# The filter's first product in two row halves, and fewer, wider transfers and register loads in a graph network kernel

### What is the reference?

```python
def reference(...):
    h = relu(layernorm(x))
    # continuous-filter layer
    hl = h @ W_lin.T
    basis = exp(-coef * (edge_weight[:, None] - centers) ** 2)      # 50 centers
    ef = (softplus(basis @ Wf1 + bf1) - log 2) @ Wf2 + bf2
    agg = segment_sum(hl[src] * ef, dst, 50000)
    x = x + (softplus(agg @ Wm1 + bm1) - log 2) @ Wm2 + bm2
    # mean-of-neighbours layer
    h = relu(layernorm(x))
    out = h @ W_self.T + b_self
    neigh = h[dst] @ W_neigh.T + b_neigh
    agg = segment_sum(neigh, src, 50000)
    return x + out + agg / clip(count(src), 1, None)[:, None]
```

### What was edited?

The first product of the filter becomes two matmuls of 256 columns, one on rows 0 to 49 and one on rows 64 to 113 of the basis, so that both halves of the partitions hold the same quad and not two quads. Its result and that of the projection share banks 0 and 1. Edge weights and keys come for two quads in one transfer of 128 different rows, from arrays laid out so on the host. Both kinds of row numbers lie in one row and are loaded to registers once a step; waits implied by others are dropped. Several temporaries of the softplus are folded into one buffer each, and ScalarE waits for a message before its clamp.

```diff
-        first_row = sb("first_row", [1, TILES], i32)
-        start_row = sb("start_row", [1, QUADS * QT], i32)
+        row_numbers = sb("row_numbers", [1, QUADS + BEHIND, 2 * QT], i32)
...
-        def row_values(row, at, n, high):
+        def row_values(at, n):
 
             return nc.values_load_multi_w_load_instructions(
-                row[0:1, bass.ds(at, n)], engines=[mybir.EngineType.SP], min_val=0, max_val=high,
+                row_numbers[:].rearrange("o k e -> o (k e)")[0:1, bass.ds(at, n)], engines=[mybir.EngineType.SP], min_val=0, max_val=ROWS,
...
-                pool.dma_start(start_row[0:1, :], off_dram.unsqueeze(0)).then_inc(starts_in, 16)
+                pool.dma_start(row_numbers[:, 0:QUADS, 0:QT], off_dram.rearrange("(o k e) -> o k e", o=1, e=QT)).then_inc(starts_in, 16)
...
-        efs, clampu, ln_out, neu, nlu, distance = efb, absu, lu, posu, msg, junk[:].rearrange("p t c -> p (t c)")
+        efs, clampu, eu, ln_out, distance = efb, absu, absu, absu, junk[:].rearrange("p t c -> p (t c)")
...
-                dst_keys = st("dst_keys", [P, 2, 2 * P], i32)
+                dst_keys = st("dst_keys", [P, 2, 2, 2 * P], i32)
...
+                neu, nlu = nclamp, nclamp
...
-                u_ps, turn_ps, proj_ps, filt_ps, _, _, nu_ps, node_ps = bank
+                _, _, turn_ps, filt_ps, _, _, nu_ps, node_ps = bank
+                u_ps, proj_ps = psum[:, 0:2, 0:2 * P], psum[:, 0:2, 2 * P:4 * P]
                 self_ps = mlp_ps = neigh_ps = node_ps
                 agg_at, rows_at = 0, 2 * P
+
+                def halves(t):
+
+                    return t[:].rearrange("p (h n) -> p h n", h=2)
+
+                def tile_of_halves(ps, t):
+
+                    return ps[:, t // 2, t % 2 * P:t % 2 * P + P]
...
-                        for half in range(2):
-                            sp.dma_start(ew[64 * half:64 * half + 64, 0, :], ins["ew_pairs"][2 * j + half, :].partition_broadcast(64)).then_inc(ew_loaded, 16)
+                        sp.dma_start(ew[:, 0, :], ins["ew_wide"][j, :, :]).then_inc(ew_loaded, 16)
...
-                    def load_windows(j, par):
-
-                        for p in range(2):
-                            up_to = j + AHEAD if p != par else j + AHEAD - 1
-                            if isinstance(up_to, int):
-                                up_to = min(up_to, QUADS - 2 + p)
-                            sp.wait_ge(msg_stored[p], half_count(up_to, p, 16))
+                    def rows_stored(stored, q, par):
+
+                        if at_first(q, 1):
+                            sp.wait_ge(stored[par], half_count(q, par, 16))
                             hold(sp, sp_passed)
+                        if there(q + AHEAD):
+                            sp.wait_ge(stored[1 - par], half_count(q + AHEAD, 1 - par, 16))
+                            hold(sp, sp_passed)
+
+                    def load_windows(j, par, starts_of):
+
+                        rows_stored(msg_stored, j, par)
                         if not at_first(j, 2):
                             sp.wait_ge(n_agg, j - 1)
                             hold(sp, sp_passed)
-                        starts_of = row_values(start_row, 4 * j, QT, ROWS)
                         for k, start in enumerate(starts_of):
                             sp.dma_start(win[half_of(k), par, k // 2, :, :].rearrange("p w c -> p (w c)"),
                                          msg_dram[bass.ds(start, SPAN), :].rearrange("(p w) c -> p (w c)", p=HALF)).then_inc(win_loaded[par], 16)
 
-                    def load_keys(q, par):
-                        if not at_first(q, 2):
-                            sp.wait_ge(x_hot, q - 1)
+                    def load_keys(q, j, slot):
+                        if not at_first(q, 4):
+                            sp.wait_ge(x_hot, q - 2)
                             hold(sp, sp_passed)
-                        for h in range(2):
-                            sp.dma_start(dst_keys[half_of(h), par, :], ins["dst_halves"][q, h, :].partition_broadcast(HALF)).then_inc(x_keys[par], 16)
-
-                    def load_hidden(q, par):
-
-                        for p in range(2):
-                            up_to = q + AHEAD if p != par else q + AHEAD - 1
-                            if isinstance(up_to, int):
-                                up_to = min(up_to, QUADS - 2 + p)
-                            sp.wait_ge(h1_stored[p], half_count(up_to, p, 16))
-                            hold(sp, sp_passed)
+                        sp.dma_start(dst_keys[:, slot, :, :].rearrange("p q e -> p (q e)"), ins["dst_wide"][j, :, :]).then_inc(x_keys[slot], 16)
+
+                    def load_hidden(q, par, firsts_of):
+
+                        rows_stored(h1_stored, q, par)
                         if not at_first(q, 2):
                             sp.wait_ge(x_sum, q - 1)
                             hold(sp, sp_passed)
-                        firsts_of = row_values(first_row, 4 * q, QT, ROWS - 1)
                         for t, first in enumerate(firsts_of):
                             sp.dma_start(hwin[half_of(t), par, t // 2, :, :].rearrange("p w c -> p (w c)"),
                                          h1_dram[bass.ds(first, SPAN), :].rearrange("(p w) c -> p (w c)", p=HALF)).then_inc(x_win[par], 16)
@@ -821,12 +822,16 @@
                             store_y(s - 11, odd)
                         if even == 0 and there(s):
                             load_ew(pair)
-                        if there(s - 6):
-                            load_windows(s - 6, even)
-                        if there(s - 11):
-                            load_keys(s - 11, odd)
-                        if there(s - 12):
-                            load_hidden(s - 12, even)
+                        blocks, tiles = there(s - 6), there(s - 6 - BEHIND)
+                        if blocks or tiles:
+                            at = 0 if blocks else QT
+                            numbers = row_values(2 * QT * (s - 6) + at, QT * (blocks + tiles))
+                        if blocks:
+                            load_windows(s - 6, even, numbers[0:QT])
+                        if even == 1 and there(s - 11):
+                            load_keys(s - 11, pair - 5, 1 - slot)
+                        if tiles:
+                            load_hidden(s - 6 - BEHIND, even, numbers[-QT:])
...
+                        nc.vector.tensor_tensor(msgw[:, par, :, 0:C].rearrange("p (h t) c -> p h t c", h=2), proj_ps.rearrange("p h (t c) -> p h t c", t=2),
+                                                efs[:].rearrange("p (h t c) -> p h t c", h=2, t=2), ALU.mult).then_inc(e_msg, 1)
...
+                    def edge_hots(q, par, slot):
+
+                        dve.wait_ge(x_keys[slot], 4 * (q - 2 * slot - par) + 16)
...
+                            soften(s - 1, u_ps, bf1_low, halves(ln_out), halves(su), e_softln, e_filter, e_soft)
...
-                            clamp(s - 1, u_ps[:], bf1_top, clampu[:], e_u, e_clamp)
+                            if there(s - 3):
+                                act.wait_ge(e_msg, s - 3 + 1)
+                            clamp(s - 1, u_ps, bf1_top, halves(clampu), e_u, e_clamp)
...
                         wait_used(pe, e_soft, q, 1)
-                        at = BASIS_AT[par]
-                        nc.tensor.matmul(u_ps[:], wf1[at:at + BASIS, :], basis[at:at + BASIS, slot, :], start=True, stop=True).then_inc(e_u, 1)
+                        for half, at in enumerate(BASIS_AT):
+                            last = nc.tensor.matmul(u_ps[:, half, :], wf1[at:at + BASIS, :], basis[at:at + BASIS, slot, 2 * P * par:2 * P * par + 2 * P],
+                                                    start=True, stop=True)
+                        last.then_inc(e_u, 1)
+
+                    def project(q):
+
+                        pe.wait_ge(e_hT, q + 1)
+                        wait_used(pe, e_msg, q, 1)
+                        for t in range(QT):
+                            last = nc.tensor.matmul(tile_of_halves(proj_ps, t), hT[:, t * P:(t + 1) * P], wlin[:], start=True, stop=True)
+                        last.then_inc(e_proj, 1)
...
-                            product(s - 2, proj_ps, hT, wlin, None, e_hT, e_msg, e_proj)
+                            if there(s - 1) and not there(s):
+                                pe.wait_ge(e_soft, s - 1 + 1)
+                            project(s - 2)
...
-        "dst_halves": dst_pad.reshape(QUADS, 2, 2, P).transpose(0, 2, 1, 3).reshape(QUADS, 2, 2 * P),
+        "dst_wide": np.repeat(dst_pad.reshape(QUADS // 2, 2, 2, 2, P).transpose(0, 3, 1, 2, 4).reshape(QUADS // 2, 2, QROWS), HALF, axis=1),
...
-        "ew_pairs": ew_pad.reshape(QUADS, P, QT).transpose(0, 2, 1).reshape(QUADS, QROWS),
+        "ew_wide": np.repeat(ew_pad.reshape(QUADS // 2, 2, P, 2, QT // 2).transpose(0, 3, 1, 4, 2).reshape(QUADS // 2, 2, QROWS), HALF, axis=1),
```

More of the change, by code:

```diff
@@ L30 @@
 LAG = 14
+BEHIND = 6
 BIN = 2 * P
@@ L393, in _ @@
```

(23 more changed lines are left out.)

### What does the profiler show before the change?

How to read it: one execution, slowest core, us unless ns; L and a number is a source line. 1 busy time by engine, 2 the same in 40 slices (tenths; PEclk the granted TensorE clock), 3 DMA queues, 4 the chain that set the end, 5 groups by cost and what they waited for, 6 DMA issues and landing times. The chain is left out here.

```text
span 1672.1 us, 50551 instructions
## 1 busy us (share of the span) xinstructions
PE 1507.7 (90%) x14320; PEld 1175.6 (70%) x14320; DVE 1348.4 (81%) x4347; ACT 1049.0 (63%) x2373; POOL 1049.6 (63%) x932
## 2 busy tenths in 40 slices
PE   3467799999999999999999999999999875999997
PEld 1123467777777777777777777877778665888886
DVE  7856678788888888888888888888888745999996
ACT  5244577777777777777777777777776412444443
POOL 5622236666666666766667677767774354777776
PEclk9678799999999999999999999999999977999999
DMA  8554257777777777877777777777676645999997
GB/s 206 121 133 115 77 150 222 209 220 219 219 221 225 219 225 213 226 217 225 215 227 214 227 198 209 205 201 204 196 213 181 165 116 173 283 279 283 283 281 209
DMA packets 292319, 343.83 MB, mean 206 GB/s; under 512 B 41019, under 2 KB 219836, under 8 KB 292226
## 3 DMA queue, kind: packets, MB, share of 16 engines
q1 hardware_dynamic: 215170, 264.97, 56.2%
q0 software_dynamic: 25312, 52.09, 11.1%
q10 hardware_dynamic: 51744, 25.70, 5.1%
HBM read 206.74 MB, written 135.86 MB: 205 GB/s over the span
## 5 line engine op out<-in xcount | busy, mean ns | idle before, releaser
L849 POOL DMA_INDIRECT xg<-in_x,srcs x392 | 407.0, 1038 | 350.4 <-issue 257.1
L862 POOL DMA_INDIRECT row_table<-row_out,posq x392 | 387.2, 988 | 169.0 <-issue 115.3
L1434 PE MATMUL psum<-bin_rows,bin_hot 64*128 64x129 f32 x3920 | 246.5, 278 | 36.6 <-DVE bin_hot L1406 35.5
L1434 PEld LDWEIGHTS psum<-bin_rows,bin_hot 64*128 64x128 f32 x3920 | 228.1, 188 | 55.1 <-DVE bin_hot L1406 41.1
L1232 PE MATMUL psum<-hot,win 64*128 64x128 f32 x2352 | 160.0, 283 | 7.9 <-DVE hot L951 7.9
L1244 PE MATMUL psum<-hotT,hwin 64*128 64x128 f32 x2352 | 161.4, 285 | 5.6 <-issue 5.1
L1137 ACT ACTIVATE xn<-xg,shift,roots 128x128 f32<-128x128 f32 x392 | 161.2, 492 | 8.2 <-DVE shift L921 7.4
L1143 ACT ACTIVATE nhT<-psum 128x512 f32<-128x512 f32 x98 | 58.5, 597 | 170.5 <-PE psum L1216 170.5
L1232 PEld LDWEIGHTS psum<-hot,win 64*128 64x128 f32 x2352 | 141.2, 190 | 20.0 <-issue 7.1
L1244 PEld LDWEIGHTS psum<-hotT,hwin 64*128 64x128 f32 x2352 | 142.5, 191 | 17.7 <-issue 6.8
L1210 PEld LDWEIGHTS psum<-wneigh,comb 128*128 128x128 f32 x784 | 97.3, 195 | 75.4 <-issue 72.6
(11 more groups left out here) (187 smaller groups left out, 3199.0 us busy)
## 6 DMA issues: line engine op xcount, KB each, us to landing
win<-msg_table SPq DMA_DIRECT2D x392, 96.8 KB
hwin<-h_table SPq DMA_DIRECT2D x392, 96.0 KB
bin_rows<-row_table SPq DMA_DIRECT2D x98, 325.0 KB, 4.2
msg_table<-msgw SPq DMA_DIRECT2D x98, 258.0 KB
nx<-in_x_nodes SPq DMA_DIRECT2D x98, 256.0 KB
h_table<-h1s SPq DMA_DIRECT2D x98, 256.0 KB
row_table<-pads SPq DMA_DIRECT2D x7, 2275.0 KB, 19.5
y_table<-ys SPq DMA_DIRECT2D x61, 256.0 KB
```

The source lines that it names most:

```text
L849: nc.gpsimd.indirect_dma_start(out=xg[:, par, t, :], out_offset=None, in_=ins["x"], in_offset=bass.IndirectOffsetOnAxis(ap=srcs[:, par, t: ...
L862: nc.gpsimd.indirect_dma_start(out=row_dram, out_offset=bass.IndirectOffsetOnAxis(ap=posq[:, par, t:t + 1], axis=0), in_=row_out[:, par, t ...
L1434: last = nc.tensor.matmul(bank[2 * slot + b][:, h * MW:(h + 1) * MW], bin_hot[half_at(b), slot % 2, w, h * P:(h + 1) * P], bin_rows[half_a ...
```

### How long did it take before?

| | before |
|---|---|
| median of 3 runs (lowest, highest) | 1669.14 us (1667.88, 1670.57) |
| profiled execution: time, span | 1673.91 us, 1672.1 us |
| PE / PEld busy | 1507.7 / 1175.6 us |
| DVE / ACT / POOL busy | 1348.4 / 1049.0 / 1049.6 us |
| mean granted TensorE clock | 0.957 |
| DMA packets, bytes | 292319, 343.83 MB |
| SyncE's queue, one step of the trace | loads of win 2.60 us, of hwin 2.42 us, of dst_keys 1.07 us; ew 1.20 us every second step |

### Did it help?

The kernel now needs 2.8% less time.

| | before | after |
|---|---|---|
| median (lowest to highest) | 1669.86 us (1667.88 to 1673.22, 4 runs) | 1622.24 us (1618.93 to 1628.38, 4 runs) |
| ratio, 95% interval | | 0.9717 (0.9683 to 0.9751) |
| profiled execution, span | 1672.1 us | 1618.9 us |
| PE / DVE busy | 1507.7 / 1348.4 us | 1456.3 / 1357.3 us |
| DMA packets | 292319 | 283017 |

The account below looks back on a forecast made before the run. The prediction took TensorE's order of work as the bound; 0.35 us saved on average over some 92 of 98 steps made 32 us, with SyncE's part giving little by itself, hence 1637 us, range 1616 to 1656.

Parts of the forecast that it names:

- TensorE's order of work sets the step: Filter pipeline: TensorE, busy 792.3 of 800 us, clocks each 11.88 us step; shortening its items shortens steps until VectorE's 10.0 us.
- The gain of the halves, 0.35 us a step: Filter's first product on TensorE, 1.05 us before: two row halves save 0.52 or 0.26 us a step, taken as 0.35.
- full pairing: Filter's first product: all four passes pair, so it takes 0.53 us and a step loses 0.52.
- pairing of the middle passes alone: Filter's first product: only middle passes pair, three slots of 0.26 us remain and a step loses 0.26.
- SyncE's part gives little by itself: Saved transfers and register loads on SyncE's queue: little gain alone, as TensorE waited only 6.8 us for VectorE.
- The sum of 92 steps by 0.35 us: Whole forecast gain: 0.35 us on average over some 92 of the 98 steps, 32 us.
- keeps VectorE from becoming the next limit: SyncE's savings shorten VectorE's waits for message windows, 29.4 us in 34 waits, part of its 1.8 us slack a step.
- Folded temporaries and ScalarE's extra wait cost nothing: Temporaries folded into one buffer and ScalarE's extra wait on the message: should cost nothing.
- The way to a slower kernel: Filter's first product: halves in shared banks do not overlap, overhead costs 0.1 us a step, 1679 us; slower given 0.08.

### Why was the prediction right on the whole, and which terms were off?

The time was forecast as 1637 us with a range of 1616 to 1656 us; measured were 1622.24 us, 47.6 us less than before.

That the range held does not confirm the path: the kernel with the halves alone, at 1652.6 us, would have lain in it too, and the forecast gain of 32 us came from one part that alone brought half of it.

**TensorE's order of work sets the step.** Half right. Before, TensorE was busy 792.3 of 800 us and seemed the only limit. But SyncE's in-order list of register loads, waits and DMA issues was just as long in the middle steps, which also store the table y; the late steps, the last 26 of the 98, do not. With the first product in two row halves alone the kernel took 1652.6 us: the steps without the store of y fell from 11.75 to 11.36 us, those with it stayed at 11.92 us (11.95 before), and TensorE idled 25.5 us of 596. **The main cause of the outcome is thus a pair: the first product of the filter takes 0.63 us instead of 1.05 us on TensorE, as its two row halves work at the same time, and the shorter list on SyncE, mostly the wide transfers, lets the middle steps use it.** Alone the parts gave 16.0 and 12.2 us, together 47.6 us. The halves with only the wide transfers gave 50.2 us (1618.4 against 1668.6 us), not to be told from the whole change.

**The gain of the halves, 0.35 us a step.** This term was mis-sized a little. The forecast weighed full pairing (0.53 us for the product) and pairing of the middle passes alone (0.79 us); it measured 0.63 us, a saving of 0.42 us. That it comes from the row halves was right: with both matmuls on the same rows the product took 1.06 us, the steps 11.75 us and the kernel 1657.2 us.

**SyncE's part gives little by itself.** This is the step that failed. It was read from TensorE's own wait for VectorE, 6.8 us in 800. Alone it took 12.2 us off the kernel (1656.4 us), as the middle steps fell from 11.95 to TensorE's unbroken 11.75 us, and the halves would have been lost in those steps without it. The sum of 92 steps by 0.35 us, 32 us, left this out: the middle steps gained 0.52 us each (11.95 to 11.42), the late ones 0.38 us. That it keeps VectorE from becoming the next limit was right in direction: VectorE's wait for the windows went from 21.3 us to none between 400 and 800 us. The limit that it removed was SyncE's, and VectorE only passed it on.

**What within SyncE's part counts.** The forecast did not part transfers from register loads. The wide transfers by themselves bring the whole relief. One register load and fewer waits, with the broadcasts kept, brought the halves from 1652.6 to 1640.8 us, and next to the wide transfers nothing that can be measured. Wide edge weights alone brought them to 1637.4 us.

**Folded temporaries and ScalarE's extra wait cost nothing.** This held. TensorE was busy 260.38 of 261 us in the late steps of the kernel after, so no such cost reaches the path there. The wait of ScalarE on the message came up once in 800 us, with 0.4 us.

**The way to a slower kernel**, halves that do not overlap and some overhead: the overlap is there. Even without it (the kernel with both matmuls on the same rows) the time would have been 1657.2 us, since SyncE's part pays and four passes cost 1.06 us against 1.05 us for two.

Of the 53.2 us between the two profiled executions 7.1 us lie behind the last first product of the filter, and the forecast has no term for them. TensorE does the same matmuls there (some 4780 records), in 345.9 us of busy time before at a mean granted clock of 0.94 and in 339.2 us after at 0.96, which is 6.7 of the 7.1 us. Over the eight profiled kernels that stretch takes 399 to 408 us, with TensorE busy for 338 to 346 us. Whether the change has a part in that clock is not shown; if it has none, this part of the difference is luck.

Left open is how much of the wide transfers' gain is memory and how much the shorter list, and why a load of four row numbers to registers on SyncE takes 0.3 us at one time and 1.3 us at another.

### What carries over to other kernels?

An engine that is busy 99% of the time can have a second limit right behind it. Before pricing a cut on the busy engine, ask of each other queue whether it waits for anybody: one that never waits is full, and the cut is worth only the distance to it. Steps that differ in one item of such a queue are a free experiment: here the late steps, without the store of y (an issue of 0.60 us in the step read and 0.34 us in the next), were already 0.2 us shorter before any change.

SyncE has no busy share in the page. Add up its issues and the gaps between them over one step, and look whether a wait on another engine stands in any gap. Shortening such a list by a known item may give back less than the item: here 0.42 us a step less of issue time shortened the step by 0.15 us.

A product of at most 64 rows (50 here) whose columns can be shared out between the two row halves of the array is worth laying out so, if its operands can be had in that layout for free, as here from the host's arrays.

### What did the runs show of the hardware?

- Two passes of 256 columns on rows 0 to 49 and two on rows 64 to 113 take 0.63 us, all four on rows 0 to 49 take 1.06 us, and two passes of 512 columns on 50 rows 1.05 us. Pairing gives back 81% of the possible half (0.42 of 0.52 us).
- One DMA issue on SyncE takes mostly 0.33 to 0.39 us for 256 KB of plain rows (the store of y once 0.60 us), and 0.53 us (1.07 / 2) for a broadcast of keys. Four window loads take 2.24 to 2.60 us. Two broadcasts of keys a step, replaced by one transfer every second step, save 0.9 us of issue time a step.
- Ahead of the loads of win, a load of row numbers to registers on SyncE took 0.30 us at the least for four numbers and 0.52 us for eight, and up to 1.38 and 1.63 us. With its waits it leaves a gap of about 1 us in the list. One of eight instead of two of four, with fewer waits, saved 0.17 us a step next to the broadcasts.
- With the same matmuls in the last stage, TensorE was busy 345.9 us at a mean granted clock of 0.94 and 339.2 us at 0.96.
